# Two banks for the attention scores, one for the turned weights: a cross-attention and FP4 feed-forward layer

## The chip, the cores and the metric

The kernel runs on one core of one Trainium2 chip. The metric is the time of one execution in device microseconds. Three runs of the kernel before took 947.77, 949.96 and 951.25 us; the median is 949.96 us.

## The reference, cut to what matters

The input x is 4 x 1024 rows of 256 columns, the context 4 x 154 rows of 192.

```python
HEADS, DIM_HEAD = 16, 64
q = (x @ Wq)...; k = (context @ Wk)...; v = (context @ Wv)...
dots = jnp.einsum('bhnd,bhmd->bhnm', q, k) * SCALE
attn = jax.nn.softmax(dots, axis=-1)
out = jnp.einsum('bhnm,bhmd->bhnd', attn, v)     # then out @ Wo + bo
...
def fp4_linear(x, w):      # both rounded to FP4 in blocks of 16, with a scale each
    return jnp.einsum('bsk,nk->bsn', fp4_quant_dequant(x), fp4_quant_dequant(w))
h = silu(fp4_linear(x, w_gate)) * fp4_linear(x, w_up)
...
x = x + xattn(layernorm(x), ctx_768, Wq, Wk, Wv, Wo, bo)
x = x + ffn(layernorm(x), w_gate, w_up, w_down)
```

## The kernel before

The 4096 rows are 32 tiles of 128 rows. Tiles go in pairs: par is 0 for the first tile of a pair (an even tile) and 1 for the second (an odd one). The work is a software pipeline written out by hand. One call of `step` stands for one tile t, and has eight slots, k = 0 to 7, one for each pair of heads. Each engine (TensorE, VectorE, ScalarE, GpSimd) has a `step` of its own with the same slots, and each runs its list strictly in order; the engines meet at semaphores that count. In slot k of tile t the engines treat

- head pair k of tile t: `scores` (q times K) on TensorE, three matmuls for a product of split numbers; the largest of each row on VectorE (`negmax`, L782); the exponentials on ScalarE (L610), which read the scores again;
- head pair k-1: the inverse of the sums on VectorE (`invert_sums`, first in VectorE's slot), the division on GpSimd (`normalise`);
- head pair k-2: `turn_probs` on TensorE, two or three transposes of the weights into PSUM (L986);
- head pair k-3: the turned weights are split into a high part on ScalarE (`weights_hi`, first in ScalarE's slot) and a low part on VectorE (`weights_lo`, second in VectorE's slot);
- head pair k-4: `attend` on TensorE (L999 to L1001), 6 or 9 matmuls that add the product of weights and B (V times Wo, made ahead) to the bank ps_o. For k below 4 these are the last head pairs of the tile before, e = t-1.

TensorE's order in a slot is scores(k), attend(k-4), turn_probs(k-2), and then the feed-forward work of tiles t-2 and t-3, the query products for later tiles, and, in some tiles, making K, V and B for the next batch (`JOBS`).

The bank ps_o is the sum over a whole tile. Its last term for tile e is attend(7) in slot 3 of step t. VectorE then adds it to the residual row (L832, into x1) and increments x1_v, and attend(0) of tile t in slot 4, which overwrites ps_o, waits for that count. The sum x1 is read by the second layer norm (L658 on, slot 4 of VectorE, and L619 on ScalarE in slot 5) and three tiles later by the copy into y (L628 on ScalarE, slot 2), which the next x1 of the same parity must wait for (y_a).

The eight PSUM banks: ps_s holds the scores, ps_t0 and ps_t1 the turned weights, by the parity of the head pair; ps_q, ps_o, ps_m, ps_g0 and ps_g1 the rest. So `scores(k)` waits for exp_a of head pair k-1, and `turn_probs` of head pair u for pT_lo of head pair u-2. The SBUF tiles pT are two, by parity, before and after.

Of the tiles, an odd one and the roll tile (the third of the four in which the next batch's operands are made) have one more operation on VectorE between negmax(4) and the layer norm: an odd tile the low part of a query product (`q_lo_part`), the roll tile the low part of B (`take_lo`).

Of the kernel before, what the change touches and what calls it, by code (L numbers as in the profile page):

```python
# [5 lines left out]
ALU = mybir.AluOpType  # L6
ACT = mybir.ActivationFunctionType
# [5 lines left out]
P = 128  # L13
# [10 lines left out]
def xattn_ffn_kernel(nc: bass.Bass, x, ctx_768, Wq, Wk, Wv, Wo, bo, w_gate, w_up, w_down, out):  # L24
    NB, N, C = x.shape
    _, M, CC = ctx_768.shape
# [6 lines left out]
    PAIRS = H // 2  # L33
# [7 lines left out]
    UM = 2 * M  # L41
# [12 lines left out]
    with ExitStack() as stack:  # L54
# [7 lines left out]
        ident = sb("ident", [P, P])  # L62
# [13 lines left out]
        K_sb = [sb(f"K_{n}", [P, PAIRS, UM], F32R) for n in ("hi", "lo")]  # L76
# [10 lines left out]
        probs = sb("probs", [P, H, MP])  # L87
# [33 lines left out]
        def bank(name):  # L121
            return stack.enter_context(nc.psum_tensor(name, [P, 512], F32))

        ps_s, ps_q, ps_o, ps_m = (bank(n) for n in ("ps_s", "ps_q", "ps_o", "ps_m"))
        ps_t = [bank("ps_t0"), bank("ps_t1")]
        ps_g = [bank("ps_g0"), bank("ps_g1")]
        BANKS = {"q": ps_q, "0": ps_g[0], "1": ps_g[1]}
        FIRST_K = "0101"

        def ctx_bank(r):  # L130
            return (ps_s, ps_t[0], ps_t[1], ps_g[0], ps_o)[r]

        ld_ctx, ld_w, ld_wkv, ld_wo, ld_wq, ld_bo = (
            sem(n) for n in ("ld_ctx", "ld_w", "ld_wkv", "ld_wo", "ld_wq", "ld_bo"))
# [22 lines left out]
        def some(count):  # L157

            return not isinstance(count, int) or count > 0
# [98 lines left out]
        def blocks(u):  # L258
            return 3 if u % 2 else 2
# [4 lines left out]
        def parts(ps, n):  # L264
            return ps[:, 0:n * P].rearrange("p (k n) -> p k n", n=P)
# [245 lines left out]
        def _(act):  # L511
            def hi_part(dst, src, ready, done):
                act.wait_ge(*ready)
                act.activation(dst, src, ACT.Copy).then_inc(done, 1)  # L514
# [57 lines left out]
            def weights_hi(t, u):  # L572
                if some(PAIRS * t + u - 1):
                    act.wait_ge(o_mm, PAIRS * t + u - 1)
                hi_part(pT[u % 2][0][:, 0:blocks(u), :], parts(ps_t[u % 2], blocks(u)), (t_mm, PAIRS * t + u + 1), pT_hi)

            def step(pair, par, own=True, before=True, gate=True, down=True, out_=True, ahead=True, queries=True,
                     setup=None):
                t = 2 * pair + par
                e, f, d = t - 1, t - 2, t - 3  # L580
                for k in range(SLOTS):
                    if before and k < 3:
                        weights_hi(e, k + PAIRS - 3)
                    if own and k >= 3:
                        weights_hi(t, k - 3)
                    if gate and k == 2:
                        hi_part(xqT[0][:, :, :], parts(ps_m, KT), (xqT_mm, f + 1), xqT_hi)
                    if down and k in (5, 6):
                        r = k - 5
                        hi_part(hqT[0][:, 3 * r:3 * r + 3, :], parts(ps_m, 3), (hqT_mm, 2 * d + r + 1), hqT_hi)  # L590
                    if own and ahead and par == 0 and k == 7:
                        hi_part(xT_all(0), parts(ps_m, 4), (xT_mm, pair + 2), xT_hi)
                    if own and queries and q_unit(par, k - 1) is not None:
                        q_hi_part(pair + par, q_unit(par, k - 1))
                    for job in jobs_before(setup, k):
                        take_hi(job, setup[1])
                    if gate and 3 <= k < Q + 3:
                        q = k - 3
                        quarter = slice(q * QF, (q + 1) * QF)
                        if q == 0 and not some(f):  # L600
                            act.wait_ge(raw_mm, RAW_T[CHUNKS])
                        elif q == 0:
                            act.wait_ge(hq_v, 6 * f - 2)
                        act.wait_ge(gu_mm, Q * f + q + 1)
                        act.activation(eh[:, quarter], ps_g[q % 2][:, 0:QF], ACT.Tanh, scale=0.5).then_inc(th_a, 1)
                    if own:
                        act.wait_ge(max_v, PAIRS * t + k + 1)
                        for s in range(2):
                            h = 2 * k + s
                            ins = act.activation(probs[:, h, 0:M], ps_s[:, s * M:(s + 1) * M], ACT.Exp,  # L610
                                                 bias=negmax[:, h:h + 1], accum_out=sums[:, h:h + 1])
                        ins.then_inc(exp_a, 1)
                    if own and ahead and k == 4:
                        layer_norm1_out(t + 3, 1 - par)
                    if before and k == 5:
                        act.wait_ge(ln2_p, 2 * e + 2)
                        if some(e):
                            act.wait_ge(xqT_mm, e)
                        act.activation(xn, x1[1 - par], ACT.Identity, bias=nm2[:, :], scale=rs2[:, :])\  # L619
                           .then_inc(xln2_a, 1)  # L620
                    if turn_at(t, k, 0) is not None:
                        chunk_hi(turn_at(t, k, 0))
                    if down and k == 2:
                        at = pair - 2 + par
                        act.wait_ge(x1_v, d + 1)
                        if some(at):
                            act.wait_ge(st_y[1 - par], 16 * at)
                        act.activation(y[1 - par], x1[1 - par], ACT.Copy).then_inc(y_a, 1)  # L628
# [4 lines left out]
        def _(dve):  # L633
            def lo_part(dst, src, hi, ready, done):

                dve.wait_ge(*ready)
                dve.tensor_tensor(dst, src, hi.bitcast(F32), ALU.subtract).then_inc(done, 1)  # L637
# [100 lines left out]

            def weights_lo(t, u):
                n = blocks(u)  # L740
                lo_part(pT[u % 2][1][:, 0:n, :], parts(ps_t[u % 2], n), pT[u % 2][0][:, 0:n, :],
                        (pT_hi, PAIRS * t + u + 1), pT_lo)

            def invert_sums(t, u):
# [16 lines left out]
            def step(pair, par, own=True, before=True, gate=True, down=True, out_=True, ahead=True, queries=True,  # L761
# [3 lines left out]
                for k in range(SLOTS):  # L765
# [14 lines left out]
                    if own:  # L780
                        dve.wait_ge(s_mm, PAIRS * t + k + 1)
                        dve.tensor_reduce(negmax[:, 2 * k:2 * k + 2],  # L782
                                          ps_s[:, 0:UM].rearrange("p (h m) -> p h m", h=2),
                                          AX_X, ALU.max, negate=True).then_inc(max_v, 1)
                    if out_ and k == 0:
                        dve.wait_ge(d_mm, c + 1)
# [8 lines left out]
                    if turn_at(t, k, 1) is not None:  # L795
                        chunk_lo(turn_at(t, k, 1))
                    if before and k == 4:
                        if some(e):
                            dve.wait_ge(xln2_a, e)
                        stats(x1[1 - par], st2, mv2, ve2, nm2, (x1_v, e + 1), ln2_v, 5 * e)  # L800
# [16 lines left out]
                    if before and k == 5:  # L817
# [4 lines left out]
                        fp4_scales(xri[:, :], xsc[:, :], xri[:, :], xq_v, 6 * e)  # L822
                        dve.wait_ge(xq_v, 6 * e + 3)
                        dve.tensor_scalar(xri[:, :], xri[:, :], TIES_DOWN, None, ALU.mult).then_inc(xq_v, 1)
                    if before and k == 3:
                        dve.wait_ge(o_mm, PAIRS * (e + 1))
                        dve.wait_ge(xr_p, e + 1)
                        if some(d + 1):
                            dve.wait_ge(y_a, d + 1)
                        elif not some(e):  # L830
                            dve.wait_ge(raw_mm, RAW_T[3])
                        dve.tensor_tensor(x1[1 - par], xr[1 - par][:, :], ps_o[:, 0:C], ALU.add).then_inc(x1_v, 1)  # L832
                    if gate and k == 6:
                        dve.wait_ge(h_v, Q * (f + 1))
                        largest(eh[:, 0:F], hri[:, :], hq_v)
# [18 lines left out]
        def _(pe):  # L854
# [113 lines left out]
            def scores(t, pair, par, u, setup):  # L968
                pe.wait_ge(q_lo, PAIRS * pair + u + 1)
                if setup and setup[0] in ("start", "roll"):  # L970
                    pe.wait_ge(k_lo, KV * setup[1] + u // 2 + 1)
                if some(PAIRS * t + u):
                    pe.wait_ge(exp_a, PAIRS * t + u)
                terms = ((1, 0), (0, 1), (0, 0))
                for i, (a, b) in enumerate(terms):
                    ins = pe.matmul(ps_s[:, 0:UM], q_sb[a][:, u, par * P:(par + 1) * P], K_sb[b][:, u, :],  # L976
                                    start=(i == 0), stop=(i == len(terms) - 1))
                ins.then_inc(s_mm, 1)

            def turn_probs(t, u):  # L980
                pe.wait_ge(norm_p, PAIRS * t + u + 1)
                if some(PAIRS * t + u - 1):
                    pe.wait_ge(pT_lo, PAIRS * t + u - 1)
                for j in range(blocks(u)):
                    at = b_at(u, j) * P
                    ins = pe.transpose(ps_t[u % 2][:, j * P:(j + 1) * P], probs_rows[:, at:at + P], ident[:, :])  # L986
                ins.then_inc(t_mm, 1)

            def attend(t, u, setup):
# [118 lines left out]
```

## Time and profile before

| | |
|---|---|
| runs | 947.77, 949.96, 951.25 us; median 949.96 |
| the profiled execution | 947.77 us, of which the span from the first to the last instruction is 945.9 us |
| mean granted TensorE clock | 0.975 |
| TensorE matmuls busy | 847.1 us, 90% of the span |
| VectorE busy | 748.0 us, 79% |
| ScalarE, GpSimd busy | 529.7 us and 530.3 us, 56% each |

An engine's busy time is the time in which at least one of its instructions ran. A line of the kernel may be a helper's: L637 is every low part, L514 every high part; the names of the tiles tell them apart. A row of the timeline has the start in us from the span's start, the duration in us, the engine, the line and the operation, then out<-in with shapes, and in brackets the idle time before it and what ended it. Consecutive starts of one engine can be nearer than the duration, as its instructions overlap.

### The profile page before, as it was taken

The page shows a single profiled execution, that of the slowest core. Times are in us where ns is not written, and L with a number is a line of the kernel's source. Part 1 is how long each engine was busy: PE and PEld are TensorE (multiplying, and loading weights), DVE is VectorE, ACT ScalarE, POOL GpSimd, SP SyncE. Part 2 cuts the span into 40 slices and gives each one's busy share as a digit, 9 for nine tenths or more (in the row PEclk, how much of TensorE's full clock was granted, in tenths as well). Part 3 has the DMA queues.
Part 4 walks back from the last instruction along what each step waited for, and adds up shares of the span by engine and source line. Part 5 has one row for each costly group of instructions (what it writes and reads, how often), then busy time and mean ns, then how long its engine had stood idle before and what let it go on. Part 6 is the DMA issues. An engine that isn't in the chain of part 4 may idle for free.

```text
span 945.9 us, 21403 instructions
## 1 busy us (share of the span) xinstructions
PE 847.1 (90%) x6254; PEld 811.9 (86%) x6254; DVE 748.0 (79%) x2176; ACT 529.7 (56%) x1879; POOL 530.3 (56%) x677
## 2 busy tenths in 40 slices
PE   3776789999999999989999999989999999999974
PEld 3666789999988999989988999989988999999863
DVE  5867688887878888877878888877877888887853
ACT  4444465656666556647656565557655555555521
POOL 2444856665545656655554656664653666666651
PEclk9989899999999999999999999999999999999986
DMA  7101000001010000001010000001000000000000
GB/s 223 40 12 51 7 18 13 23 13 40 13 34 18 14 24 12 22 14 41 12 35 18 13 23 12 22 8 35 23 7 24 13 23 12 11 11 12 10 9 11
DMA packets 19869, 23.13 MB, mean 24 GB/s; under 512 B 2642, under 2 KB 18234, under 8 KB 19770
## 3 DMA queue, kind: packets, MB, share of 16 engines
q1 hardware_dynamic: 19770, 21.94, 7.6%
q8 instruction: 47, 0.77, 0.3%
q14 instruction: 52, 0.43, 0.1%
HBM read 17.74 MB, written 4.19 MB: 23 GB/s over the span
## 4 chain that ended last, share of the span: by engine, by line
PE 63%; DVE 20%; issue 6%; ACT 5%; POOL 3%; DMA 1%; DVEq 0%; ACTq 0%; POOLq 0%; SPq 0%
PE ps_s L976 9%; PE ps_g L1016 9%; PE ps_q L938 8%; PE ps_o L999 5%; PE ps_o L1001 5%; PE ps_o L1000 5%; PE ps_t L986 5%; DVE negmax L782 3%; PE ps_g L901 3%; PE ps_m L1026 3%; ACT probs L610 2%; DVE pT_lo L637 2%; PE ps_m L1028 2%; PE ps_m L1027 2%; PE ps_m L866 2%
## 5 line engine op out<-in xcount | busy, mean ns | idle before, releaser
L472 POOL TENSOR_TENSOR probs<-probs,rsum 128x308 f32<-128x308 f32 x256 | 180.1, 704 | 261.5 <-DVE rsum L746 261.5
L610 ACT ACTIVATE probs<-ps_s,negmax 128x154 f32<-128x154 f32 x512 | 194.7, 386 | 233.8 <-DVE negmax L782 232.7
L999 PE MATMUL ps_o<-B_sb,pT_lo 128*128 128x256 f32 x640 | 181.4, 283 | 1.0 <-DVE x_both L832 0.9
L1001 PE MATMUL ps_o<-B_sb,pT_hi 128*128 128x256 f32 x640 | 181.6, 284 | 0.0
L1000 PE MATMUL ps_o<-B_sb,pT_hi 128*128 128x256 f32 x640 | 181.0, 283 | 0.0
L782 DVE TENSOR_REDUCE negmax<-ps_s 128x2 f32<-128x308 f32 x256 | 121.0, 473 | 64.8 <-PE ps_s L976 62.7
L637 DVE TENSOR_TENSOR pT_lo<-ps_t,pT_hi 128x256 fp32r<-128x256 f32 (+1 forms) x256 | 121.8, 476 | 33.4 <-ACT pT_hi L514 31.5
L1016 PE MATMUL ps_g<-WGU,xqT_hi 128*128 128x352 f32 x512 | 136.6, 349 | 3.5 <-DVE B_sb L637 1.9
L999 PEld LDWEIGHTS ps_o<-B_sb,pT_lo 128*128 128x128 f32 x640 | 121.6, 190 | 1.4 <-issue 1.4
L1001 PEld LDWEIGHTS ps_o<-B_sb,pT_hi 128*128 128x128 f32 x640 | 122.1, 191 | 0.0
L1000 PEld LDWEIGHTS ps_o<-B_sb,pT_hi 128*128 128x128 f32 x640 | 121.8, 190 | 0.0
L976 PE MATMUL ps_s<-K_hi,q_lo 128*128 128x308 f32 x256 | 90.1, 352 | 35.3 <-ACT probs L610 30.8
L514 ACT ACTIVATE pT_hi<-ps_t 128x256 fp32r<-128x256 f32 (+1 forms) x256 | 111.2, 434 | 11.5 <-issue 4.6
L986 PE MATMUL ps_t<-ident,probs 128*128 128x128 f32 x640 | 112.7, 274 | 0.0
L610 ACT ACTIVATION_READ_ACCUMULATOR probs<-ps_s,negmax 128x1 f32 x512 | 100.9, 197 | 0.0
L1016 PEld LDWEIGHTS ps_g<-WGU,xqT_hi 128*128 128x128 f32 x512 | 85.1, 193 | 4.8 <-issue 2.6
L938 PE MATMUL ps_q<-xT_hi,Wq_lo 128*128 128x256 f32 x256 | 80.0, 313 | 7.6 <-DVE q_lo L637 4.5
L976 PEld LDWEIGHTS ps_s<-K_hi,q_lo 128*128 128x128 f32 x256 | 48.5, 189 | 44.5 <-ACT probs L610 21.1
L441 POOL TENSOR_TENSOR hn<-hn,hc 128x704 f32<-128x704 f32 x32 | 54.5, 1703 | 52.1 <-DVE hc L692 52.1
L1016 PE MATMUL ps_g<-WGU,xqT_lo 128*128 128x352 f32 x256 | 83.5, 326 | 0.0
L976 PE MATMUL ps_s<-K_hi,q_hi 128*128 128x308 f32 x256 | 78.3, 306 | 0.0
L976 PE MATMUL ps_s<-K_lo,q_hi 128*128 128x308 f32 x256 | 77.9, 304 | 0.0
(149 smaller groups left out, 2259.7 us busy)
## 6 DMA issues: line engine op xcount, KB each, us to landing
xa<-in_x_dram SPq DMA_DIRECT2D x33, 128.0 KB, 2.1
xr<-in_x_dram SPq DMA_DIRECT2D x32, 128.0 KB, 2.0
out_dram<-y_xn SPq DMA_DIRECT2D x32, 128.0 KB, 1.7
W_sb<-in_L_xattn_Wk_dram SPq DMA_DIRECT2D x4, 512.0 KB, 3.3
W_sb<-in_L_xattn_Wv_dram SPq DMA_DIRECT2D x3, 512.0 KB, 3.6
probs<-in_L_xattn_Wq_dram SPq DMA_DIRECT2D x1, 1024.0 KB, 9.1
Wo_sb<-in_L_xattn_Wo_dram SPq DMA_DIRECT2D x1, 1024.0 KB, 8.4
VT<-in_ctx_dram SPq DMA_DIRECT2D x1, 384.0 KB
```

The source lines that it names most:

```text
L472: pool.tensor_tensor(unit, unit, rsum[:, 2 * u:2 * u + 2].unsqueeze(2) .to_broadcast([P, 2, M]), ALU.mult).then_inc(norm_p, 1)
L514: act.activation(dst, src, ACT.Copy).then_inc(done, 1)
L610: ins = act.activation(probs[:, h, 0:M], ps_s[:, s * M:(s + 1) * M], ACT.Exp, bias=negmax[:, h:h + 1], accum_out=sums[:, h:h + 1])
L637: dve.tensor_tensor(dst, src, hi.bitcast(F32), ALU.subtract).then_inc(done, 1)
L782: dve.tensor_reduce(negmax[:, 2 * k:2 * k + 2], ps_s[:, 0:UM].rearrange("p (h m) -> p h m", h=2), AX_X, ALU.max, negate=True).then_inc(max ...
L938: ins = pe.matmul(ps_q[:, 0:2 * P], Wq_sb[w][:, k, u * P:(u + 1) * P], xT[x_][:, k, :], start=(i == 0), stop=(i == len(terms) - 1))
L976: ins = pe.matmul(ps_s[:, 0:UM], q_sb[a][:, u, par * P:(par + 1) * P], K_sb[b][:, u, :], start=(i == 0), stop=(i == len(terms) - 1))
L986: ins = pe.transpose(ps_t[u % 2][:, j * P:(j + 1) * P], probs_rows[:, at:at + P], ident[:, :])
L999: pe.matmul(ps_o[:, 0:C], lo[:, j, :], w[:, 0:C], start=first, stop=False)
L1000: pe.matmul(ps_o[:, 0:C], hi[:, j, :], w[:, C:2 * C], start=False, stop=False)
L1001: ins = pe.matmul(ps_o[:, 0:C], hi[:, j, :], w[:, 0:C], start=False, stop=last)
L1016: ins = pe.matmul(ps_g[q % 2][:, 0:2 * QF], x_[:, k, :], WGU[:, k, a, :, q * QF:(q + 1) * QF], start=(i == 0), stop=(i == len(terms) - 1))
```

## The change

The two banks ps_t0 and ps_t1 become one bank ps_t, and the one bank ps_s becomes ps_s0 and ps_s1, by the parity of the head pair. `scores(u)` now waits for exp_a of head pair u-2 in place of u-1; `turn_probs(u)` waits for pT_lo of head pair u-1 in place of u-2. The addition that makes x1 moves on VectorE from the end of slot 3 to slot 4, behind negmax(4), the query product's low part, the jobs' low parts, and ahead of the layer norm's statistics. ScalarE's copy of x1 into y moves from the end of slot 2 to the end of slot 3. No instruction is added or removed.

```diff
-        ps_s, ps_q, ps_o, ps_m = (bank(n) for n in ("ps_s", "ps_q", "ps_o", "ps_m"))
-        ps_t = [bank("ps_t0"), bank("ps_t1")]
+        ps_t, ps_q, ps_o, ps_m = (bank(n) for n in ("ps_t", "ps_q", "ps_o", "ps_m"))
+        ps_s = [bank("ps_s0"), bank("ps_s1")]
...
-                    if down and k == 2:
+                    if down and k == 3:
                         at = pair - 2 + par
                         act.wait_ge(x1_v, d + 1)
...
                     if before and k == 4:
+                        dve.wait_ge(o_mm, PAIRS * (e + 1))
+                        dve.wait_ge(xr_p, e + 1)
+                        if some(d + 1):
+                            dve.wait_ge(y_a, d + 1)
+                        elif not some(e):
+                            dve.wait_ge(raw_mm, RAW_T[3])
+                        dve.tensor_tensor(x1[1 - par], xr[1 - par][:, :], ps_o[:, 0:C], ALU.add).then_inc(x1_v, 1)
                         if some(e):
                             dve.wait_ge(xln2_a, e)
...
-                    if before and k == 3:
-                        dve.wait_ge(o_mm, PAIRS * (e + 1))
...
-                        dve.tensor_tensor(x1[1 - par], xr[1 - par][:, :], ps_o[:, 0:C], ALU.add).then_inc(x1_v, 1)
...
-                if some(PAIRS * t + u):
-                    pe.wait_ge(exp_a, PAIRS * t + u)
+                if some(PAIRS * t + u - 1):
+                    pe.wait_ge(exp_a, PAIRS * t + u - 1)
...
-                if some(PAIRS * t + u - 1):
-                    pe.wait_ge(pT_lo, PAIRS * t + u - 1)
+                if some(PAIRS * t + u):
+                    pe.wait_ge(pT_lo, PAIRS * t + u)
```

## Rows read from the trace of the kernel before

**Rows 1.** The page's head and part 1: busy us, share, instructions.
```profile
span 945.9 us, 21403 instructions
PE 847.1 (90%) x6254; PEld 811.9 (86%) x6254; DVE 748.0 (79%) x2176; ACT 529.7 (56%) x1879; POOL 530.3 (56%) x677
```
**Rows 2.** TensorE's waits: waiter <- releaser, us in total, times, longest us.
```profile
PE ps_s L976 <- ACT probs L610: 30.8, 35, 2.4
...
PE ps_o L999 <- DVE x_both L832: 0.9, 1, 0.9
```
**Rows 3.** Timeline, slot 7 of an odd tile (first three) and of an even one.
```profile
533.32 0.41 PE L976 MATMUL ps_s<-K_hi,q_lo 128*128 128x308 f32 x1 [1.05 <-ACT probs L610]
...
534.44 0.40 DVE L637 TENSOR_TENSOR pT_lo<-ps_t,pT_hi 128x256 fp32r<-128x256 f32 x1
...
534.91 0.49 PE L986 MATMUL ps_t<-ident,probs 128*128 128x128 f32 x3
...
557.49 0.41 PE L976 MATMUL ps_s<-K_hi,q_lo 128*128 128x308 f32 x1 [0.61 <-ACT probs L610]
...
558.61 0.40 DVE L637 TENSOR_TENSOR pT_lo<-ps_t,pT_hi 128x256 fp32r<-128x256 f32 x1
...
559.09 0.49 PE L986 MATMUL ps_t<-ident,probs 128*128 128x128 f32 x3
```
**Rows 4.** Timeline, an even tile around slots 4 and 5.
```profile
544.14 0.42 ACT L628 ACTIVATE y_xn<-x_both 128x256 f32<-128x256 f32 x1
...
547.09 0.20 ACT L610 ACTIVATION_READ_ACCUMULATOR probs<-ps_s,negmax 128x1 f32 x1
...
547.27 0.41 DVE L832 TENSOR_TENSOR x_both<-xr,ps_o 128x256 f32<-128x256 f32 x1
...
548.51 0.28 PE L999 MATMUL ps_o<-B_sb,pT_lo 128*128 128x256 f32 x1
...
548.71 0.48 DVE L782 TENSOR_REDUCE negmax<-ps_s 128x2 f32<-128x308 f32 x1 [0.24 <-PE ps_s L976]
...
549.11 0.42 DVE L658 BATCH_NORM_STATS2 small<-x_both 128x6 f32<-128x256 f32 x1
...
551.74 0.31 PE L976 MATMUL ps_s<-K_hi,q_hi 128*128 128x308 f32 x1
...
552.08 0.48 DVE L782 TENSOR_REDUCE negmax<-ps_s 128x2 f32<-128x308 f32 x1 [0.27 <-PE ps_s L976]
```
**Rows 5.** Timeline, an odd tile: attend(0), the statistics, and slot 5.
```profile
524.70 0.28 PE L999 MATMUL ps_o<-B_sb,pT_lo 128*128 128x256 f32 x1
...
525.62 0.42 DVE L658 BATCH_NORM_STATS2 small<-x_both 128x6 f32<-128x256 f32 x1
...
527.21 0.31 PE L976 MATMUL ps_s<-K_hi,q_hi 128*128 128x308 f32 x1
...
527.91 0.47 DVE L782 TENSOR_REDUCE negmax<-ps_s 128x2 f32<-128x308 f32 x1
```
**Rows 6.** Timeline, the roll tile: attend(0) and the statistics.
```profile
495.86 0.28 PE L999 MATMUL ps_o<-B_sb,pT_lo 128*128 128x256 f32 x1
...
497.06 0.42 DVE L658 BATCH_NORM_STATS2 small<-x_both 128x6 f32<-128x256 f32 x1
```
**Rows 7.** Timeline, the second tile: the one wait of attend(0) for x1.
```profile
91.88 0.41 DVE L832 TENSOR_TENSOR x_both<-xr,ps_o 128x256 f32<-128x256 f32 x1
...
92.44 0.36 PE L999 MATMUL ps_o<-B_sb,pT_lo 128*128 128x256 f32 x1 [0.90 <-DVE x_both L832]
```
**Rows 8.** Stretches: us, PE, PEld, DVE, ACT, POOL busy (x), PEclk, DMA share, GB/s.
```profile
418.00:421.00 3.00, 0.95 (x7) 0.75 (x7) 0.61 (x2) 0.49 (x1) 1.05 (x1) 1.00 0.02 5
421.00:424.00 3.00, 3.00 (x19) 3.00 (x18) 2.52 (x7) 1.16 (x6) 2.09 (x3) 0.61 0.16 52
...
866.00:870.00 4.00, 2.76 (x22) 2.52 (x19) 3.38 (x12) 2.52 (x11) 1.28 (x2) 1.00 0.00 0
```

More of the change, by code:

```diff
@@ L130, in ctx_bank @@
         def ctx_bank(r):
-            return (ps_s, ps_t[0], ps_t[1], ps_g[0], ps_o)[r]
+            return (ps_s[0], ps_s[1], ps_t, ps_g[0], ps_o)[r]
         ld_ctx, ld_w, ld_wkv, ld_wo, ld_wq, ld_bo = (
@@ L574, in weights_hi @@
                     act.wait_ge(o_mm, PAIRS * t + u - 1)
-                hi_part(pT[u % 2][0][:, 0:blocks(u), :], parts(ps_t[u % 2], blocks(u)), (t_mm, PAIRS * t + u + 1), pT_hi)
+                hi_part(pT[u % 2][0][:, 0:blocks(u), :], parts(ps_t, blocks(u)), (t_mm, PAIRS * t + u + 1), pT_hi)
             def step(pair, par, own=True, before=True, gate=True, down=True, out_=True, ahead=True, queries=True,
@@ L609, in step @@
                             h = 2 * k + s
-                            ins = act.activation(probs[:, h, 0:M], ps_s[:, s * M:(s + 1) * M], ACT.Exp,
+                            ins = act.activation(probs[:, h, 0:M], ps_s[k % 2][:, s * M:(s + 1) * M], ACT.Exp,
                                                  bias=negmax[:, h:h + 1], accum_out=sums[:, h:h + 1])
@@ L740, in weights_lo @@
                 n = blocks(u)
-                lo_part(pT[u % 2][1][:, 0:n, :], parts(ps_t[u % 2], n), pT[u % 2][0][:, 0:n, :],
+                lo_part(pT[u % 2][1][:, 0:n, :], parts(ps_t, n), pT[u % 2][0][:, 0:n, :],
                         (pT_hi, PAIRS * t + u + 1), pT_lo)
@@ L782, in step @@
                         dve.tensor_reduce(negmax[:, 2 * k:2 * k + 2],
-                                          ps_s[:, 0:UM].rearrange("p (h m) -> p h m", h=2),
+                                          ps_s[k % 2][:, 0:UM].rearrange("p (h m) -> p h m", h=2),
                                           AX_X, ALU.max, negate=True).then_inc(max_v, 1)
@@ L824, in step @@
                         dve.tensor_scalar(xri[:, :], xri[:, :], TIES_DOWN, None, ALU.mult).then_inc(xq_v, 1)
-                    if before and k == 3:
-                        dve.wait_ge(o_mm, PAIRS * (e + 1))
[L827 to L831, printed above, removed]
-                        dve.tensor_tensor(x1[1 - par], xr[1 - par][:, :], ps_o[:, 0:C], ALU.add).then_inc(x1_v, 1)
                     if gate and k == 6:
@@ L971, in scores @@
                     pe.wait_ge(k_lo, KV * setup[1] + u // 2 + 1)
-                if some(PAIRS * t + u):
-                    pe.wait_ge(exp_a, PAIRS * t + u)
+                if some(PAIRS * t + u - 1):
+                    pe.wait_ge(exp_a, PAIRS * t + u - 1)
                 terms = ((1, 0), (0, 1), (0, 0))
                 for i, (a, b) in enumerate(terms):
-                    ins = pe.matmul(ps_s[:, 0:UM], q_sb[a][:, u, par * P:(par + 1) * P], K_sb[b][:, u, :],
+                    ins = pe.matmul(ps_s[u % 2][:, 0:UM], q_sb[a][:, u, par * P:(par + 1) * P], K_sb[b][:, u, :],
                                     start=(i == 0), stop=(i == len(terms) - 1))
@@ L981, in turn_probs @@
                 pe.wait_ge(norm_p, PAIRS * t + u + 1)
-                if some(PAIRS * t + u - 1):
-                    pe.wait_ge(pT_lo, PAIRS * t + u - 1)
+                if some(PAIRS * t + u):
+                    pe.wait_ge(pT_lo, PAIRS * t + u)
                 for j in range(blocks(u)):
                     at = b_at(u, j) * P
-                    ins = pe.transpose(ps_t[u % 2][:, j * P:(j + 1) * P], probs_rows[:, at:at + P], ident[:, :])
+                    ins = pe.transpose(ps_t[:, j * P:(j + 1) * P], probs_rows[:, at:at + P], ident[:, :])
                 ins.then_inc(t_mm, 1)
```

## The prediction

> **What bounds the kernel now.** I read the page's busy shares first, then TensorE's waits, then the timeline of the three engines through one pair of tiles. The shares say that TensorE is the bound: its matmuls run for 847.1 of 945.9 us, and VectorE is next with 748.0 [rows 1]. So the reader is to ask of every edit only whether TensorE waits more or less. The list of waits says what there is to win: TensorE stood 30.8 us, in 35 pieces, ahead of `scores` for the exponentials of the head pair before, and this is the wait that the change loosens. For x1 it stood once, for 0.9 us [rows 2]. The timeline says where in a tile these things lie. In the steady tiles the wait for the exponentials falls in slot 7: 1.05 us in an odd tile, 0.61 us in an even one, and the pattern repeats over the run [rows 3]. In slots 1 to 6 TensorE's matmuls follow each other with next to no gap, and VectorE works through a backlog that it clears in slot 0 and 1.
>
> **Part 1, the second bank for the scores.** It can remove at most the 30.8 us of [rows 2]. But what does TensorE meet next in slot 7? Behind scores(7) come attend(3) and turn_probs(5). With one bank for the turned weights, turn_probs(5) must wait for pT_lo(4), which VectorE makes in slot 7 too, second in its list. In the odd tile pT_lo(4) starts at 534.44 and takes 0.40, so it ends at 534.84; turn_probs(5) started at 534.91 [rows 3]. In the even tile it ends at 558.61 + 0.40 = 559.01 and turn_probs(5) started at 559.09 [rows 3]. So the turn already starts 0.07 or 0.08 us behind the end of what it will now have to wait for. Nothing that releases pT_lo(4) gets earlier: VectorE is in its own backlog then. TensorE will run scores(7) and attend(3) about a microsecond sooner and then stand ahead of the turn for the same microsecond. I put the gain of part 1 at nothing in slot 7. The bounds are 0 and 30.8 us; I take 0, since both kinds of tile show the same 0.07 us, and leave 1 to 3 us to the few waits outside slot 7.
>
> **Part 2, the single bank for the turned weights, in the other slots.** In slots 0 to 5 of the steady tiles I read pT_lo(k-3) ahead of turn_probs(k-2), so the new wait finds its count there. In slot 6 of an odd tile it is some tenths late, but slot 7 stands anyway, so it is hidden by that wait. Its cover gone, it would cost about 0.4 us in half of the tiles, some 6 us. I take 0.
>
> **Part 3, x1 behind negmax(4).** This is what decides. Before, x1 starts at 547.27 and ends at 547.68, 0.83 us before attend(0) starts at 548.51, so attend(0) never waits [rows 4]. After, x1 stands behind negmax(4), and negmax(4) needs scores(4), the very work in front of attend(0) on TensorE. TensorE must now stop after scores(4) until VectorE has reduced the scores and added x1. No slack elsewhere can hide it, as the chain starts with TensorE's own last instruction. x1 will take the place where the statistics start now, since they wait for nothing there.
>
> - Even tile: the statistics start at 549.11 [rows 4]. x1 takes 0.41, and from the end of x1 (91.88 + 0.41 = 92.29) to the start of attend(0) (92.44) the one row that shows this wait has 0.15 [rows 7]. So attend(0) starts at 549.11 + 0.56 = 549.67 and not at 548.51: 1.16 us of standing.
> - Odd tile, where the query product's low part comes first: 525.62 + 0.56 = 526.18 against 524.70, that is 1.48 us [rows 5].
> - Roll tile, with B's low part first: 497.06 + 0.56 = 497.62 against 495.86, that is 1.76 us [rows 6].
>
> Behind attend(0) all of TensorE's list is queued: turn_probs(2), the hidden transposes, gate and up, scores(5). Who waits for scores(5)? negmax(5), and so the exponentials, the second layer norm's output and VectorE's chain down to pT_lo(4) in slot 7, which is where TensorE stops next. In the even tile negmax(5) was already waiting for scores(5) (0.27 us, [rows 4]), so the whole 1.16 passes on. The same holds for the roll tile, I think. In the odd tile scores(5) ended at 527.21 + 0.31 = 527.52 and VectorE came to it only at 527.91 [rows 5]. That 0.38 (rounded) is slack, so 1.48 - 0.38 = 1.10 passes on, and as TensorE stands for VectorE in slot 7, the 0.38 comes back there.
>
> Sum over the tiles. There are 32, and attend(0) behind an x1 occurs in 31. Even ones and the last: 13 x 1.16 = 15.1. Odd ones: 14 x 1.10 = 15.4. Roll tiles: 3 x 1.76 = 5.3. The second tile of all I leave out, as start-up work on VectorE holds it already [rows 7]. Total 35.8 us. A matmul behind a stop takes 0.41 in place of 0.30 [rows 3], so each new stop may cost up to 0.1 more, 3 us over 30. This goes against the 1 to 3 us that I left to part 1.
>
> **Part 4, the copy into y** takes 0.42 us of ScalarE [rows 4] and now stands between exp(3) and weights_hi(1). exp(3) ends at 547.29 [rows 4], so the copy ends near 547.7, and weights_hi(1) and pT_lo(1) follow about 0.3 us later than now. negmax(4) waited 0.24 us for TensorE at 548.71 [rows 4], which hides most of it. Cost 0; at most 0.1 us a tile, 3 us, if not. x1 needs the copy's count only near 549.1. The loads of the residual rows are queued on SyncE behind x1_v and start up to one slot later. The row is needed more than three slots on, GpSimd's addition of the bias included, so this costs nothing.
>
> **The sum.** The profiled execution took 947.77 us, of which 945.9 is span. 947.8 + 35.8 = 983.6. That execution was the fastest of the three. On the median of 949.96 the same sum gives 985.8. I predict 985 us.
>
> **The rivals.**
>
> *VectorE catches up (955 us).* While TensorE stands in slot 4, VectorE works, so it could reach slot 7 earlier relative to TensorE and the standing there, 30.8 us in all, would shrink away: 949.96 + 35.8 - 30.8 = 955. For it: VectorE is behind TensorE in slot 7. Against it: in slot 5 VectorE itself waits for scores(5) in even tiles and has only 0.38 us of lag in odd ones [rows 4, 5], so its backlog of slots 6 and 7 starts from TensorE's delayed work and not from its own.
>
> *Faster (about 920 us).* The exponentials' wait goes and nothing takes its place: 949.96 - 30.8 = 919. This needs both that turn_probs(5) is not held in slot 7 and that x1 is hidden in slot 4. It decides as soon as the new stop in slot 4 is under 30.8/31 = 1.0 us a tile, with the slot 7 gain kept. For it: the list of waits names the exponentials and hardly anything else. Against it: the 0.07 us of [rows 3], and the chain scores(4), negmax(4), x1, attend(0), which starts at TensorE itself. The Trainium skill (Perfetto Trace Analysis, Optimizing Tensor Performance, Matmuls) says that independent groups of matmuls should rotate through different PSUM banks, so that one is emptied while the next is computed. By that rule the second score bank brings the time of this rival; here the trace disagrees, as the bank taken from the turned weights is needed at the same moment.
>
> *The clock falls (1035 us).* After a stretch with TensorE busy for 0.95 of 3 us the next 3 us were granted 0.61 of the clock [rows 8]. If every new stop did this, it would cost about (1 - 0.61) x 3 = 1.2 us and with the ramp behind it perhaps 1.7, so 30 x 1.7 = 51 on top of 985. Against it: a stretch with 2.76 of 4 us busy, about what slot 4 will look like, kept 1.00 [rows 8]. The Trainium skill (TensorE: Matmul & The Clock Gate, A second HAM failure mode: psum-queue depth-cycling) tells of short idle times between groups of matmuls that make the clock swing; that is this rival, and the last stretch speaks against it at this size.
>
> *No change (948 to 952 us).* The slot 7 wait moves to slot 4 and the sizes happen to cancel. The rows give no reason for equality.
>
> **How the numbers follow.** Forecast 0.67, VectorE catches up 0.13, faster 0.10, the clock 0.06, no change 0.04. The forecast's own range is 975 to 995: 985 less the odd tiles passing on only half (8 us) and a few outside gains, or plus 3 for restarts, 3 for the copy and 3 for larger stops. To hold 8 in 10 I reach down to the catching-up case: 952 to 998. The measurement can tell no change from 0.5%, some 5 us. Faster by more 0.10, within 0.05, slower 0.85.
>
> **What would show it.** Right: TensorE's waits have attend(0) (L999) on x1 (L832) 30 times with 35 to 45 us in total, and none of scores on the exponentials; turn_probs (L986) on pT_lo with 20 to 35 us in slot 7; the clock near 0.97. In the timeline x1 stands directly behind negmax(4) or the low part, and attend(0) 0.15 us behind its end. Wrong: a wait for x1 well under 30 us in total, a turn that does not wait in slot 7, or a standing in slot 4 that is there while the span grows by less than 20 us, which would mean that VectorE catches up.

## The result, and the profile after

The changed kernel took 983.94 us (median of 4, 982.71 to 985.96) against 949.28 us for the kernel before: 1.0366 of it, 95% interval 1.0337 to 1.0395. The forecast was 985 us. The profiled execution took 986.75 us, of which 984.9 us is span.

The shares first, from the page of the changed kernel, as in [rows 1].

```profile
span 984.9 us, 21389 instructions
PE 857.0 (87%) x6254; PEld 812.8 (83%) x6254; DVE 757.5 (77%) x2176; ACT 534.0 (54%) x1879; POOL 529.5 (54%) x677
```

The work is the same and the span is 39.0 us longer: TensorE's share fell from 90 to 87%. So time was added between its matmuls. The waits of TensorE in the changed kernel (waiter, releaser, us in total, times, longest) answer to [rows 2]:

```profile
PE ps_t L985 <- DVE pT_lo L637: 35.3, 40, 3.2
PE ps_o L998 <- DVE x_both L804: 33.9, 28, 2.4
...
PE ps_o L998 <- issue: 4.6, 3, 1.5
```

`scores` no longer waits for the exponentials: the 30.8 us are gone. `turn_probs` has taken their place, with 35.3 us. The wait of attend(0) for x1 went from 0.9 to 33.9 us. The 4.6 us called "issue" belong to it too; they are the three roll tiles, as the timeline further down shows. Slot 7 of an odd tile and of an even one in the changed kernel, for [rows 3]:

```profile
556.42 0.40 DVE L637 TENSOR_TENSOR pT_lo<-ps_t,pT_hi 128x256 fp32r<-128x256 f32 x1
...
556.97 0.52 PE L985 MATMUL ps_t<-ident,probs 128*128 128x128 f32 x3 [0.70 <-DVE pT_lo L637]
...
582.39 0.52 PE L985 MATMUL ps_t<-ident,probs 128*128 128x128 f32 x3 [0.80 <-DVE pT_lo L637]
583.28 0.39 PE L1025 MATMUL ps_m<-WD,hqT_lo 128*128 128x256 f32 x1 [0.37 <-DVE xT_lo L637]
```

The turn of the odd tile starts 0.15 us behind the end of pT_lo(4) (556.82). The last row is a second, shorter wait of slot 7, which stood in the kernel before too (0.46 us in the same place of a steady pair). Slot 4 of an even tile, for [rows 4]:

```profile
570.37 0.30 PE L975 MATMUL ps_s<-K_hi,q_hi 128*128 128x308 f32 x1
571.66 0.35 PE L998 MATMUL ps_o<-B_sb,pT_lo 128*128 128x256 f32 x1 [0.99 <-DVE x_both L804]
...
570.71 0.48 DVE L782 TENSOR_REDUCE negmax<-ps_s 128x2 f32<-128x308 f32 x1
571.11 0.41 DVE L804 TENSOR_TENSOR x_both<-xr,ps_o 128x256 f32<-128x256 f32 x1
...
575.30 0.48 DVE L782 TENSOR_REDUCE negmax<-ps_s 128x2 f32<-128x308 f32 x1 [1.01 <-PE ps_s L975]
```

Four of these lines are the chain: scores(4), negmax(4), x1, attend(0). x1 ends at 571.52 and attend(0) starts 0.14 us later. The last row is negmax(5): it now waits 1.01 us for scores(5), where it waited 0.27 before, so VectorE does not run ahead. In an odd tile and in a roll tile x1 has one more operation in front; the rows answer to [rows 5] and [rows 6]:

```profile
545.33 0.30 PE L975 MATMUL ps_s<-K_hi,q_hi 128*128 128x308 f32 x1
546.95 0.35 PE L998 MATMUL ps_o<-B_sb,pT_lo 128*128 128x256 f32 x1 [1.32 <-DVE x_both L804]
...
740.00 0.30 PE L975 MATMUL ps_s<-K_hi,q_hi 128*128 128x308 f32 x1
741.84 0.36 PE L998 MATMUL ps_o<-B_sb,pT_lo 128*128 128x256 f32 x1 [1.54 <-issue]
...
741.33 0.41 DVE L804 TENSOR_TENSOR x_both<-xr,ps_o 128x256 f32<-128x256 f32 x1
```

The roll tile's wait is put down to "issue", but attend(0) starts 0.10 us behind the end of x1 (741.74): it is the same wait. Idle time counts from the modelled end of the last matmul. Without a wait, an attend starts 0.14 us behind the last start of the scores (548.51, [rows 4], and 548.37 for those scores in the same timeline). So the delay is the difference of the starts less 0.14: 1.29 - 0.14 = 1.15 us in the even tile, 1.62 - 0.14 = 1.48 in the odd one, 1.84 - 0.14 = 1.70 in the roll tile.

In the steady part the clock did not fall; its mean over the execution is 0.973, against 0.975 before. The stretch around slot 4 of the even tile above, in the changed kernel (columns as in [rows 8]):

```profile
569.00:573.00 4.00, 3.01 (x24) 2.79 (x23) 3.10 (x12) 2.71 (x11) 2.47 (x5) 1.00 0.05 14
```

### The profile page after: what moved, and what is told of

Same layout as the page of the kernel before. It is cut to its first block, busy times and chain, and to the rows that moved or that the text cites. A ratio compares the mean times of both kernels' runs of the same rounds, so it can differ in the third digit from the quotient of the medians.

```text
span 984.9 us, 21389 instructions
## 1 busy us (share of the span) xinstructions
PE 857.0 (87%) x6254; PEld 812.8 (83%) x6254; DVE 757.5 (77%) x2176; ACT 534.0 (54%) x1879; POOL 529.5 (54%) x677
## 4 chain that ended last, share of the span: by engine, by line
PE 63%; DVE 21%; issue 8%; ACT 4%; POOL 2%; DMA 1%; DVEq 1%; SPq 0%; POOLq 0%; ACTq 0%
PE ps_g L1015 10%; PE ps_q L937 8%; PE ps_s L975 8%; PE ps_t L985 5%; PE ps_o L998 5%; PE ps_o L1000 5%; PE ps_o L999 5%; DVE negmax L782 3%; DVE pT_lo L637 3%; PE ps_m L865 3%; PE ps_g L900 3%; PE ps_m L1025 3%; PE ps_m L1027 2%; PE ps_m L1026 2%; DVE scales L667 2%
## 5 line engine op out<-in xcount | busy, mean ns | idle before, releaser
L998 PE MATMUL ps_o<-B_sb,pT_lo 128*128 128x256 f32 x640 | 183.6, 287 | 38.5 <-DVE x_both L804 33.9
L985 PE MATMUL ps_t<-ident,probs 128*128 128x128 f32 x640 | 115.0, 278 | 35.9 <-DVE pT_lo L637 35.3
L985 PEld LDWEIGHTS ps_t<-ident,probs 128*128 128x128 f32 x640 | 73.8, 141 | 47.3 <-issue 45.7
L975 PE MATMUL ps_s<-K_hi,q_lo 128*128 128x308 f32 x256 | 87.1, 340 | 3.6 <-issue 3.6
```

Source lines behind the costliest of these rows:

```text
L975: ins = pe.matmul(ps_s[u % 2][:, 0:UM], q_sb[a][:, u, par * P:(par + 1) * P], K_sb[b][:, u, :], start=(i == 0), stop=(i == len(terms) - 1))
L985: ins = pe.transpose(ps_t[:, j * P:(j + 1) * P], probs_rows[:, at:at + P], ident[:, :])
L998: pe.matmul(ps_o[:, 0:C], lo[:, j, :], w[:, 0:C], start=first, stop=False)
```

## The experiments

The period of one steady pair of tiles (the distance of the same instruction in two successive pairs, in the profile of each kernel) shows a kernel's steady state without its start and end. The ratios are of whole executions, each against executions of the kernel before that ran beside it (their medians were 949.28, 948.42, 947.38 and 946.74 us), so a ratio can't be worked out from the first row.

| kernel | pair, us | median, us | ratio to the kernel before, 95% |
|---|---|---|---|
| before | 48.70 | 949.28 | 1 |
| the change | 51.11 | 983.94 | 1.0366 (1.0337 to 1.0395) |
| banks only | 48.72 | 944.47 | 0.9963 (0.9939 to 0.9987) |
| x1 and copy moved only | 51.19 | 986.65 | 1.0413 (1.0379 to 1.0447) |
| x1 ahead of negmax(4) | 49.44 | 953.31 | 1.0062 (1.0041 to 1.0084) |
| the same, early copy | 49.19 | 949.79 | 1.0031 (1.0013 to 1.0048) |
| copy late only | 48.74 | 948.30 | 1.0008 (0.9989 to 1.0027) |
| x1 directly behind negmax(4) | 50.78 | 979.61 | 1.0341 (1.0300 to 1.0382) |
| tail moved, old banks | 48.63 | 945.56 | 0.9980 (0.9964 to 0.9996) |
| tail moved, new banks | 48.11 | 934.62 | 0.9862 (0.9825 to 0.9898) |
| tail and scales moved, old banks | 47.57 | 934.26 | 0.9859 (0.9837 to 0.9882) |
| tail and scales moved, new banks | 47.36 | 929.33 | 0.9818 (0.9785 to 0.9851) |

### Which part costs

Banks only: the changed kernel with both moves undone.

```diff
-                    if down and k == 3:
+                    if down and k == 2:
...
                     if before and k == 4:
-                        dve.wait_ge(o_mm, PAIRS * (e + 1))
...
-                        dve.tensor_tensor(x1[1 - par], xr[1 - par][:, :], ps_o[:, 0:C], ALU.add).then_inc(x1_v, 1)
...
+                    if before and k == 3:
+                        dve.wait_ge(o_mm, PAIRS * (e + 1))
...
+                        dve.tensor_tensor(x1[1 - par], xr[1 - par][:, :], ps_o[:, 0:C], ALU.add).then_inc(x1_v, 1)
```

> Two banks for the scores and one for the turned weights as after the change, but the addition that makes x1 stays at the end of slot 3 and the copy into y at the end of slot 2. Theory (the move of x1 is the whole cost, and the freed wait for the exponentials is taken over by turn_probs(5) waiting for pT_lo(4) in slot 7): 946 to 951 us, TensorE's wait of turn_probs on pT_lo 25 to 40 us, none of attend(0) on x1. Rival 1 (the second score bank is worth what the wait list says): about 919 us. Rival 2 (the single bank for the turned weights costs, in slot 6 of the odd tiles, 0.4 us each and more): 955 us or above.

Measured: 944.47 us. The waits of TensorE in this kernel, and two rows of its slots 6 and 7 of an odd tile:

```profile
PE ps_t L986 <- DVE pT_lo L637: 42.7, 55, 3.3
...
531.59 0.41 PE L986 MATMUL ps_t<-ident,probs 128*128 128x128 f32 x2 [0.36 <-DVE pT_lo L637]
...
534.91 0.52 PE L986 MATMUL ps_t<-ident,probs 128*128 128x128 f32 x3 [0.71 <-DVE pT_lo L637]
```

The turn of slot 7 starts at 534.91, where it started in the kernel before [rows 3]. That both read the same to the hundredth is chance, as the two start-ups differ by some tenths; the firm reading is the pair, 48.72 against 48.70 us. The 1.05 us of waiting is cut in two, 0.36 in slot 6 and 0.71 in slot 7, with the sum unchanged. The first rival (919 us) and the second (955 us) are out. Two bounds of the theory were missed: the wait of the turn is 42.7 us in total where 25 to 40 were expected (6.4 of them are the pieces in slot 6 of odd tiles), and the time is 0.4% lower, just below 946 to 951.

The 0.4% does not come from the steady part. From the first negmax to the last the two profiles take 863.65 and, before, 864.08 us. What differs between the executions is the mean granted clock: 0.975 to 0.984 in the eight of this kernel (mean 0.978), 0.969 to 0.981 in the nineteen of the kernel before (mean 0.974). At 0.975 and 0.976 the one took 945.66 to 948.11 us and the other 945.07 to 948.72. So most of the 0.4% goes with the clock; whether the banks have a part in that clock is not shown. In the profile of the kernel before, the clock is below 1.00 in places of the first 112 us, in the last 34, and at one place between, the first of these two stretches of 2 us (columns as in [rows 8]):

```profile
422.00:424.00 2.00, 2.00 (x12) 2.00 (x11) 1.51 (x5) 1.16 (x6) 1.30 (x2) 0.50 0.19 66
...
638.00:640.00 2.00, 2.00 (x19) 2.00 (x18) 1.69 (x6) 1.38 (x6) 1.26 (x3) 1.00 0.10 37
```

The first follows a stop of TensorE of 2.05 us (before 420.62), the second one of 2.38 us (before 637.38). So a stop of this length is followed by half the clock at one place and not at another.

Moves only: the banks of the kernel before, with x1 and the copy moved as in the change.

> The banks as before the change; only the addition that makes x1 (behind negmax(4)) and the copy into y (end of slot 3) are moved. Theory: 983 to 988 us, the same as with the banks, attend(0) waiting 35 us for x1, and scores(7) still waiting 25 to 31 us for the exponentials. Rival (VectorE catches up while TensorE stands, so that the wait in slot 7 shrinks once it is the exponentials' again): 955 to 970 us. Rival 2 (the cost comes from both parts together): under 970 us.

Measured: 986.65 us, a pair in 51.19 us. The waits of TensorE in it:

```profile
PE ps_o L998 <- DVE x_both L804: 33.6, 28, 2.1
PE ps_s L975 <- ACT probs L610: 25.8, 34, 2.4
```

The whole cost is in the moves. The exponentials' wait stays at 25.8 of 30.8 us though TensorE now stands for about a microsecond or more in slot 4 of each tile. So VectorE does not catch up but for the lag of the odd tiles: their wait in slot 7 went from 1.05 to 0.70 us. Both rivals are out.

### Which move, and why there

x1 ahead of negmax(4), still in slot 4; nothing else differs from the change.

```diff
+                    if before and k == 4:
+                        dve.wait_ge(o_mm, PAIRS * (e + 1))
...
+                        dve.tensor_tensor(x1[1 - par], xr[1 - par][:, :], ps_o[:, 0:C], ALU.add).then_inc(x1_v, 1)
                     if own:
                         dve.wait_ge(s_mm, PAIRS * t + k + 1)
...
                     if before and k == 4:
-                        dve.wait_ge(o_mm, PAIRS * (e + 1))
...
-                        dve.tensor_tensor(x1[1 - par], xr[1 - par][:, :], ps_o[:, 0:C], ALU.add).then_inc(x1_v, 1)
```

> The changed kernel with x1 still in slot 4 of VectorE, but ahead of negmax(4) in place of behind it (the copy into y stays at the end of ScalarE's slot 3). Theory (what costs is that x1 hangs on scores(4), not that it is a slot later): x1 can run while TensorE does scores(4), behind pT_lo(1), which ends about 0.2 us ahead of the end of scores(4); attend(0) then starts 0 to 0.5 us late and the time is 950 to 962 us. Rival (any place in slot 4 is too late, as exp(3), the copy into y and pT_lo(1) stand ahead of it): 975 us or above.

Measured: 953.31 us. Four fifths of the cost go by passing one instruction of 0.48 us (in the pair, 1.67 of 2.41 us). A slot later is not the matter; hanging on scores(4) is. What remains shows on VectorE in slot 4 of an even tile of this kernel:

```profile
548.12 0.56 DVE L637 TENSOR_TENSOR pT_lo<-ps_t,pT_hi 128x384 fp32r<-128x384 f32 x1 [0.52 <-ACT pT_hi L514]
548.60 0.41 DVE L787 TENSOR_TENSOR x_both<-xr,ps_o 128x256 f32<-128x256 f32 x1
```

pT_lo(1) waits for its high part, which stands behind the late copy, and x1 stands behind pT_lo(1). The next kernel is the same with the copy back at the end of slot 2:

> The changed kernel with x1 ahead of negmax(4) in slot 4 and the copy into y back at the end of slot 2. The same kernel with the late copy took 953.3 us, 1.0062 of the kernel before. Theory (the late copy delays weights_hi(1), pT_lo(1) and so x1 by about 0.3 us in the even tiles, and this is what is left of the cost): 0.997 to 1.000 of the kernel before, 944 to 948 us. Rival (the rest is x1's own place behind exp(3) and pT_lo(1), whatever the copy): 1.004 to 1.008, 951 to 955 us.

Measured: 949.79 us, 1.0031 of the kernel before, between both expectations. Here too the clock has a part: the twelve executions had 0.976 to 0.984 (mean 0.980), and the two at 0.976 took 952.84 and 953.06 us, where the kernel before took 945.30 to 946.74 at the same clock beside them. At like clock this is nearer to the rival. The wait of an even tile's attend(0) falls from 0.37 to 0.27 us and that of most odd tiles goes. The pair says how much: of the 0.74 us that were left, the copy was 0.25, a third. The other 0.49 us are x1's place: against the banks-only kernel, scores(5) of the even tile starts 0.49 us later in a steady pair, and the end of the pair as much. The copy late, alone, in the kernel before:

> The kernel before with only the copy into y moved from the end of ScalarE's slot 2 to the end of slot 3. Theory (the copy is hidden but for some tenths at pT_lo(1)): 946 to 951 us, no change beyond 3 us. Rival (the copy in front of weights_hi(1) is what the moved x1 pays for in slot 4): 953 us or above.

Measured: 948.30 us, 1.0008 with 1 in the interval. Alone it is hidden. It costs only where x1 stands behind what it delays.

x1 directly behind negmax(4), ahead of the low parts of q and of B:

```diff
                                           AX_X, ALU.max, negate=True).then_inc(max_v, 1)
+                    if before and k == 4:
+                        dve.wait_ge(o_mm, PAIRS * (e + 1))
...
+                        dve.tensor_tensor(x1[1 - par], xr[1 - par][:, :], ps_o[:, 0:C], ALU.add).then_inc(x1_v, 1)
...
                     if before and k == 4:
-                        dve.wait_ge(o_mm, PAIRS * (e + 1))
...
-                        dve.tensor_tensor(x1[1 - par], xr[1 - par][:, :], ps_o[:, 0:C], ALU.add).then_inc(x1_v, 1)
```

> The changed kernel with x1 directly behind negmax(4), ahead of the query product's low part and of the low part of B. Theory (each operation of VectorE between negmax(4) and x1 costs its own length): odd tiles stand 0.33 us less (14 of them, 4.6 us) and roll tiles 0.6 us less (3, 1.8 us), so 984 - 6 = 978 us, and the odd tiles' wait falls from 1.32 to the even tiles' 0.99. Rival (in odd tiles the 0.38 us of VectorE's lag was already covering this, so it passes on nothing): 982 to 985 us with the shorter waits.

Measured: 979.61 us, and 0.99 us of waiting in odd tiles as in even ones, where they had 1.32. The pair is 51.11 - 50.78 = 0.33 us shorter, the length by which an operation of 0.41 us moves the next start. The intervals of the ratios overlap with the change's, so the verdict rests on the pair: each operation between the two costs its own length, and the rival (nothing passes on) is out.

### What sets the wait in slot 7

The kernels above say that the wait of slot 7 moves from semaphore to semaphore. The next ones ask what holds it. Tail moved: the reduction over the hidden blocks (L667, 0.89 us) and two operations on xc go from the end of slot 6 to behind negmax(7), once with the old banks and once with the new.

```diff
-                    if gate and k == 6:
+                    if gate and k == 7:
                         dve.wait_ge(h_v, Q * (f + 1))
                         largest(eh[:, 0:F], hri[:, :], hq_v)
-                    if before and k == 6:
+                    if before and k == 7:
```

> The kernel before with 1.5 us of VectorE's work (the largest of the hidden blocks, and the two operations on xc) taken from the end of slot 6 to behind negmax(7). Theory: with one score bank scores(7) waits for exp(6), which hangs on negmax(6), and that lies ahead of the moved work: no change in slot 7, 946 to 951 us. Rival (VectorE's backlog as such sets the wait, so any work moved out of slot 6 helps): 930 us or below.

> The banks-only kernel with the same 1.5 us of VectorE's work moved behind negmax(7). Theory: here turn_probs(5) hangs on pT_lo(4), which stands right behind the moved work; it can then start as soon as its high part is there, some 0.8 us earlier, and TensorE gains 0.6 us in an even and 0.8 us in an odd tile: about 930 us (925 to 940), the wait of turn_probs on pT_lo down to under 15 us. Rival (pT_lo(4) is held by its high part on ScalarE behind exp(6), not by VectorE's own order): 944 to 951 us.

Measured: 945.56 us with the old banks, where the wait for the exponentials stays, and 934.62 us with the new ones. The first row of TensorE's waits, with the old banks and with the new:

```profile
PE ps_s L976 <- ACT probs L610: 32.0, 44, 2.1
...
PE ps_t L986 <- DVE pT_lo L637: 28.8, 50, 3.4
```

With one score bank, slot 7 hangs on exp(6) and so on negmax(6), which lies ahead of the moved work. With two, it hangs on pT_lo(4), which lies behind it. So the banks are worth something, but only together with VectorE's order. With the old banks the time is 0.4 us below the expected range. With the new ones the gain is 14 us where 18 were expected, and the wait of the turn is 28.8 us in total where under 15 were (15.1 of them between 130 and 900 us). It has gone from slot 7 of most tiles, but 0.33 us in slot 6 of odd tiles stay, and 0.26 us in slot 0 of even tiles and 0.29 us in slot 3 of odd ones come up.

Tail and scales moved: the four operations on xn's scales too, from slot 5 to behind negmax(6).

```diff
-                    if before and k == 5:
+                    if before and k == 6:
                         dve.wait_ge(xln2_a, e + 1)
```

> The banks-only kernel with two groups of VectorE's work made late: the largest of the hidden blocks and the two operations on xc behind negmax(7), and the four small operations on xn's scales (1.1 us and the 0.9 us wait for ScalarE ahead of them) from the end of slot 5 to behind negmax(6). Theory: pT_lo(3) and negmax(6) come 1 to 2 us earlier, and with them exp(6) and pT_lo(4), so the waits of turn_probs in slots 6 and 7 go: 922 to 930 us. Rival (GpSimd's chain on xn then comes late for the transposes in slot 1): above 935 us.

> The kernel before, its banks untouched, with the same two groups made late. Theory (the standing in slot 7 was VectorE's order, whichever bank is doubled): negmax(6) comes 1 to 2 us earlier, so exp(6) is there when scores(7) wants it: 922 to 932 us, about as with the banks. Rival (the second score bank is needed to use it, as each scores(k) hangs on exp(k-1)): 938 us or above.

Measured: 929.33 us with the new banks and 934.26 us with the old. Both are faster than the kernel before and the changed one. Without the second score bank the wait for the exponentials is still 18.5 us (51 times, some 0.2 us each), so 0.21 us of a pair is what the banks give on top. With the banks I expected 922 to 930 and with the old ones 922 to 932, so the second missed by 2 us: VectorE's order carries most of the gain, not all of it.

## Why the prediction was right

- **Part 1, gain nothing.** The bound of 30.8 us was not touched. With the banks alone the pair kept its length, and the whole kernel moved by 0.4%, most of which goes with the granted clock. In one size the working was off: the turn does not start 0.07 or 0.08 us behind pT_lo(4) once it waits for it, but 0.15. The rule of the Trainium skill (Perfetto Trace Analysis, Optimizing Tensor Performance, Matmuls), rotate independent groups of matmuls through banks, did not bring 919 us here: the rotation was taken from the turned weights. It did pay once VectorE's order let it, 945.56 against 934.62 us.
- **Part 2, the single bank costs nothing elsewhere.** The wait of 0.36 us in slot 6 of odd tiles came in the banks-only kernel, and was taken off slot 7's as said. In the changed kernel, where TensorE has stood in slot 4 before, four waits of some 0.16 us in slots 6 are what is left of it.
- **Part 3.** The wait for x1 came 31 times with 38.5 us in total (33.9 and the 4.6 put down to "issue"), within the 35 to 45 us named beforehand. Worked out were 1.16, 1.48 and 1.76 us; measured 1.15, 1.48 and 1.70. That 0.38 of the odd tile's stay inside shows in the wait of slot 7, 1.05 less 0.70. For the pair that makes 2.26 us; measured 51.11 - 48.70 = 2.41. The difference of 0.15 is the restart: the first attend behind a stop takes 0.35 in place of 0.28, twice a pair, which had been left at up to 0.1 a stop.
- **Part 4.** The copy costs nothing alone (1.0008). Inside the change it delays pT_lo(1), which waits 0.52 us for its high part, but negmax(4) still starts with scores(4)'s end.
- **The sum.** 35.8 us against 34.7 us between the medians and 39.0 us between the two spans. The sum lacks the restarts (about 0.07 x 30 = 2 us) and the second tile, put at nothing, where attend(0) waited 2.44 us in place of 0.90. With both, if the second tile's passes on whole, it comes to about 39 us, the difference of the spans. So the agreement with the medians is better than the terms and in part luck: 949.28 is the highest of the four medians of the kernel before, and the moves alone cost 38.2 us against executions beside them.
- **The rivals.** VectorE catches up: out, as negmax(5) waits 1.01 us for TensorE in even tiles, and with the moves alone 25.8 of the 30.8 us of waiting for the exponentials stay. The clock: out, 1.00 in the stretch with 3.01 of 4 us busy; the Trainium skill's swinging clock (TensorE: Matmul & The Clock Gate, A second HAM failure mode: psum-queue depth-cycling) did not come in the steady part with stops of this length. Faster: out by the first experiment.

## What to carry to other kernels

A total in the list of waits is what one semaphore holds, not what its removal gives: look in the same slot for the next thing that the engine will want, and compare its end with the start of the work that wants it. Where two engines run fixed lists, ask of each moved instruction whether it now stands behind something that the waiting engine itself has to finish first; then no slack can hide the stop itself, and the price is the length of the chain, times the passes, less what a later wait gives back (0.35 of 1.48 us in the odd tiles). A double buffer pays only if the producer's order lets it: here the reordering with the old banks gave 1.4%, the banks alone nothing in the steady pair (0.4% of the whole, most of it with the clock), and both 1.8%. When a difference is under 1%, compare the pair's length and the granted clock of the executions before giving it a cause.

## What the runs showed of the hardware

A wait of TensorE for VectorE costs 0.10 to 0.15 us from the end of the releasing instruction to the start of the matmul, and the first matmul of 256 columns behind it takes 0.35 in place of 0.28 us. Stops of 1.0 to 1.5 us in every tile left the granted clock at 1.00: between 444 and 924 us of the changed kernel no stretch of 4 us shows less. Single stops of 1.7 to 2.4 us were followed by a granted clock of 0.50, the lower of the two levels (1.2 and 2.4 GHz), in some cases and not in others: in the kernel before after 2.05 us but not after 2.38, and near 415 us after 1.74 us with the tail moved and the new banks, but not after 1.76 with the old ones. The time of an execution goes with this: of the nineteen of the kernel before that ran beside the banks-only kernel, the one with the lowest mean clock (0.969) took 950.85 us and the one with the highest (0.981) 943.33.
